# Folding the first pair's adjacency rows on GpSimd before VectorE's degree sums

**Profile.** The page is one execution under the profiler, slowest core; times in us unless marked ns, Lnnn a source line. Parts: engine busy times, 40 slices in busy tenths (PEclk is TensorE's granted clock), DMA queues, the critical chain, the costliest instruction groups (busy, mean ns, idle before and its releaser), DMA issues.

```text
span 472.8 us, 8406 instructions; the slowest of 8 cores (465.2 to 472.8 us)
## 1 busy us (share of the span) xinstructions
PE 441.7 (93%) x2978; PEld 363.8 (77%) x2978; DVE 347.3 (73%) x841; ACT 295.9 (63%) x621; POOL 123.7 (26%) x127
## 2 busy tenths in 40 slices
PE   7789999989999999999998899999999999999980
PEld 7577777767889877989887667777788976989770
DVE  5788889985668555587865998998565755577866
ACT  3458989884845228447564998997484336446552
POOL 1000400022744272020429360000368350010211
PEclk9798999999999999999998999999999999999995
DMA  7589768969900200005198697910700000000002
GB/s 174 173 206 305 211 170 224 228 147 304 334 2 1 68 0 1 0 2 202 19 244 212 150 207 227 259 67 2 231 16 1 0 1 0 1 1 1 1 0 89
DMA packets 29800, 52.98 MB, mean 112 GB/s; under 512 B 2032, under 2 KB 12400, under 8 KB 29680
## 3 DMA queue, kind: packets, MB, share of 16 engines
q1 hardware_dynamic: 29760, 52.45, 40.6%
HBM read 41.96 MB, written 14.68 MB: 120 GB/s over the span
## 4 chain that ended last, share of the span: by engine, by line
PE 80%; ACT 7%; DVE 6%; issue 4%; DMA 2%; SPq 0%; POOLq 0%; DVEq 0%; POOL 0%; ACTq 0%
PE bank L799 15%; PE bank L776 12%; PE bank L950 10%; PE bank L939 7%; PE bank L983 6%; PE bank L755 6%; PE bank L698 4%; PE bank L758 3%; PE bank L724 3%; PE bank L739 3%; PE bank L857 2%; PE bank L871 2%; PE bank L821 2%; DMA pT<-in_x_turned 2%; ACT probs L1210 2%
## 5 line engine op out<-in xcount | busy, mean ns | idle before, releaser
L1210 ACT ACTIVATE probs<-masked,nmax 128x512 f32<-128x512 f32 x128 | 91.9, 723 | 20.3 <-DVE nmax L1572 20.3
L1572 DVE CUSTOM_DVE_ANT_0 masked<-bank,mask 128x512 f32<-128x512 f32 x128 | 84.8, 680 | 11.9 <-PE bank L939 10.8
L950 PE MATMUL bank<-ident,probs 128*128 128x128 f32 x512 | 77.2, 275 | 2.8 <-ACT probs L1210 1.8
L950 PEld LDWEIGHTS bank<-ident,probs 128*128 128x128 f32 x512 | 62.4, 141 | 16.8 <-issue 5.3
L939 PE MATMUL bank<-stk 128*128 128x512 f32 x128 | 60.3, 477 | 4.8 <-DVE nmax L1572 2.4
L1454 DVE TENSOR_TENSOR hid_lo<-hid_z_cat,hid_hi 128x512 fp32r<-128x512 f32 x32 | 22.7, 710 | 32.0 <-ACT hid_z_cat L1115 31.7
L1202 ACT ACTIVATE pT<-bank 128x512 f32<-128x512 f32 x72 | 42.1, 590 | 2.8 <-PE bank L950 2.8
L1107 ACT ACTIVATE hid_hi<-hid_z_cat,vectors 128x512 fp32r<-128x512 f32 x32 | 23.1, 722 | 32.7 <-PE bank L799 32.0
L776 PE MATMUL bank<-stk,v_hi 128*128 128x512 f32 x128 | 41.4, 404 | 0.0
L1789 POOL COPY rexp<-rr 128x256 f32<-128x256 f32 x16 | 6.4, 401 | 127.3 <-DVE rr L1602 127.3
L1594 DVE COPY pT<-bank 128x512 f32<-128x512 f32 x56 | 38.3, 685 | 1.0 <-PE bank L950 1.0
(11 more groups left out here) (180 smaller groups left out, 1087.7 us busy)
## 6 DMA issues: line engine op xcount, KB each, us to landing
stk<-qk_parts SPq DMA_DIRECT2D x56, 256.0 KB, 6.4
qk_parts<-adjT_raw SPq DMA_DIRECT2D x8, 512.0 KB, 3.3
adjT_raw<-in_adj_turned SPq DMA_DIRECT2D x4, 1024.0 KB, 10.6
v_lo<-whole_V SPq DMA_DIRECT2D x4, 1024.0 KB, 10.5
qk_parts<-pT SPq DMA_DIRECT2D x6, 512.0 KB, 6.6
probs<-in_adj SPq DMA_DIRECT2D x2, 1024.0 KB, 13.7
pT<-in_adj SPq DMA_DIRECT2D x2, 1024.0 KB, 14.3
res<-in_x SPq DMA_DIRECT2D x4, 512.0 KB, 10.2
```

The lines of the kernel that those rows point to most:

```text
L950: last = pe.transpose(bank[:, k * P:(k + 1) * P], PR[:, t % PROBS, k * P:(k + 1) * P], ident[:, :])
L1210: act.activation(PR[:, i % PROBS, :], SM[:, i % MASKED, :], ACT.Exp, scale=-1.0, bias=NMAX[:, i % MASKED:i % MASKED + 1], accum_out=RS[:, ...
L1572: dve.tensor_tensor_reduce(SM[:, i % MASKED, :], banks[4 + i % SCORE_BANKS][:, :], MASK[s][:, b, :], -float(HD) ** -0.5, 3.0e38, ALU.add, ...
```

**Starting point.**

- time, median of 3 runs: 472.74 us (472.24 to 473.67)
- time of the profiled execution: 474.95 us
- its span, slowest core (core 6): 472.8 us
- spans of all cores: 465.2 to 472.8 us
- TensorE busy (PE): 441.7 us, 93%
- VectorE busy (DVE): 347.3 us, 73%
- ScalarE busy (ACT): 295.9 us, 63%
- GpSimd busy (POOL): 123.7 us, 26%
- chain that ended last: PE 80%, ACT 7%, DVE 6%, issue 4%

**Task.**

```python
# layer 0: attention of 8 heads under the adjacency mask
scores = jnp.einsum('bhqd,bhkd->bhqk', q, k) / np.float32(np.sqrt(HD))
scores = jnp.where(adj[:, None, :, :] > 0, scores, jnp.float32(NEG))
attn = jax.nn.softmax(scores, axis=-1)
...
# layer 3: degrees
d_out = jnp.sum(adj, axis=1)
d_in = jnp.sum(adj, axis=2)
s_out = jnp.where(d_out != 0, jax.lax.rsqrt(d_out), 0.0)
s_in = jnp.where(d_in != 0, jax.lax.rsqrt(d_in), 0.0)
A_norm = s_out[:, :, None] * adj * s_in[:, None, :]
```

**Patch.** GpSimd adds the right half of the adjacency rows to the left half, three times for each slot of the first pair: 512 columns become 256, 128 and 64. The result lies in the space of `AG`, which the attention writes later. VectorE sums the 64 columns; both of these sums now stand behind tile 9 of the first stream. The mask of slot 1 moves from tile 8 to tile 7, and the masks of the first pair wait for the loads themselves and no longer for the degree sums. ScalarE waits for the first fold of slot 0 before its first exponential, and for the first fold of slot 1 before a transposed tile is written over slot 1's rows. The second pair is as before but for its mask of slot 1, which also moves to tile 7.

```diff
-DEGREE_AT, MASK_AT = 5, 8
+DEGREE_AT, MASK_AT = 9, 7
+
+FOLDS = 3
...
+        FOLD = [AG[s][:, :, :].rearrange("p c (b d) -> p (c b) d", d=D) for s in SLOTS]
...
+                            if it == 1 and SET_TILES <= t < 2 * SET_TILES and j == 2:
+                                act.wait_ge(folded, FOLDS + 1)
...
                             act.wait_ge(*dve_max.at(it, i))
+                            if (it, i) == (1, 0):
+                                act.wait_ge(folded, 1)
...
                 def degree_in(it, s):
 
-                    dve.wait_ge(*adj_loaded[s].at(it, "adj"))
-
-                    if it > 0:
+                    if it == 0:
+                        dve.wait_ge(folded, FOLDS * (s + 1))
+                    else:
+                        dve.wait_ge(*adj_loaded[s].at(it, "adj"))
                         dve.wait_ge(*pool_deg.at(it, (s, 5)))
-                    dve.tensor_reduce(DEG[s][:, 1, :], ADJ[s], AX.X, ALU.add).then_inc(*dve_din.step(s))
+                    dve.tensor_reduce(DEG[s][:, 1, :], ADJ[s] if it else FOLD[s][:, :, 0:N >> FOLDS], AX.X, ALU.add).then_inc(*dve_din.step(s))
 
                 def make_mask(it, s):
 
 
-                    dve.wait_ge(*dve_din.at(it, s))
+                    dve.wait_ge(*(dve_din.at(it, s) if it else adj_loaded[s].at(0, "adj")))
                     dve.tensor_scalar(MASK[s][:, :, :], ADJ[s], 0.0, NEG, ALU.is_le, ALU.mult).then_inc(*dve_mask.step(s))
...
                 split_qkv(2)
-                degree_in(0, 0)
                 for w in range(2):
                     lo_part(0, 1, 0, w)
                 make_mask(0, 0)
...
                         elif i == DEGREE_AT:
-                            degree_in(0, 1)
+                            for s in SLOTS:
+                                degree_in(0, s)
                         if i == MASK_AT:
                             make_mask(it - 1, 1)
...
+                for s in SLOTS:
+                    pool.wait_ge(*adj_loaded[s].at(0, "adj"))
+                    for n in range(FOLDS):
+                        whole_rows, half = (FOLD if n else ADJ)[s], N >> n + 1
+                        if n:
+                            pool.wait_ge(folded, FOLDS * s + n)
+                        pool.tensor_tensor(FOLD[s][:, :, 0:half], whole_rows[:, :, 0:half], whole_rows[:, :, half:2 * half],
+                                           ALU.add).then_inc(folded, 1)
```

More of the change, by code:

```diff
@@ L311, in build @@
         sel_made = once("selection_made")
+        folded = once("first_adjacencies_folded")
         pe_sel = once("first_stack_in_psum")
```

**Outcome.** Change in run time: -0.43%.

| | before | after |
|---|---|---|
| time, median | 472.90 us | 471.44 us |
| ratio after to before | | 0.9957, 95% interval 0.9943 to 0.9972 |
| span of the profiled execution, slowest core | 472.8 us | 470.9 us (core 6) |
| VectorE busy | 347.3 us | 344.4 us |
| GpSimd busy | 123.7 us | 133.8 us |

What follows compares the result with a forecast made beforehand. VectorE was taken to set the pace at the start of the first pair's attention; its 1.6 us gain plus 1.1 us slack gave up to 2.7 us, about 1 us if the clock fell; 2.1 us was taken: 470.6 us, range 468.8 to 472.8.

Steps and rivals of the forecast that it cites:

- two cases, 2.7 us and about 1 us: First pair's attention: TensorE comes forward up to 2.7 us if its clock stays up; about 1 us if it falls again.
- Slot 0's sum ahead of the stream costs nothing.: Ahead of the first tiles: removing this 2.28 us sum frees nothing, as VectorE then idles 1.34 us for ScalarE.
- VectorE gains 1.6 us: First stream: 2.28 us removed at tile 5, two sums of about 0.35 us each added at tile 9.
- TensorE can come forward by more than VectorE gains, up to 2.7 us: First stream: VectorE had about 1.1 us of slack once TensorE ran slowly, so up to 2.7 us if the clock stays up.
- The earlier mask at tile 7 may open a new gap and bring the clock down.: At tile 7, the 1.22 us mask may open a gap; if the clock falls again, about 1 us is left.
- TensorE then ran from 36 to 40 us at a granted clock of 0.58 and 0.56: Behind slot 1's sum: TensorE idles 1.86 us, then runs at this clock; afterwards nearly always busy to about 90 us.
- The folds end near 26 us, before anything needs them.: GpSimd, idle 6 to 40 us: 8.7 us of folds for both slots end before the first exponential at 27.3 us.
- The strongest rival: Folds and VectorE's mask and splits disturb each other in SBUF; first tiles 2 to 3 us late, 474.5 us; chance of slower 0.07.

**Why the prediction was right.**

**The main cause.** The time fell from 472.9 to 471.4 us, ratio 0.9957 (0.9943 to 0.9972), because slot 1's degree sum, 2.28 us of VectorE between two score tiles, no longer stops TensorE. VectorE set the pace of the first tiles, and behind that sum TensorE waited 1.87 us. With the sums of both slots cut to 0.74 us together and put behind tile 9, this wait is gone. From the first masked tile to the second spread copy behind tile 17 a core needs 21.53 us instead of 23.83 us (medians of eight cores). These 2.3 us lie within the interval of the result, 1.3 to 2.7 us; the 0.3 us between 2.3 and 2.0 us is less than the cores differ by from there to the end.

**What was forecast was 470.6 us, a gain of 2.1 us, in a range of 468.8 to 472.8 us.** Measured were a median of 471.44 us and, by the ratio, 2.0 us. That the two gains agree to 0.1 us is partly luck: 2.1 us was a value chosen between two cases, 2.7 us and about 1 us, and neither came. The steps:

- *Slot 0's sum ahead of the stream costs nothing.* Right. With this sum put back in full the kernel took 471.1 us, ratio 0.9953 (0.9931 to 0.9975), and VectorE still waited for ScalarE behind it on five of eight cores, 1.17 us on one. On the three others a fold had held up VectorE just ahead of the sum, and the wait was used up.
- *VectorE gains 1.6 us: 2.28 us go, two sums of 0.35 us come.* Right. The two take 0.74 us together, so 1.54 us are gained. The first half of the stretch, up to the first spread copy, shows just that: 13.6 us on all eight cores before, 12.0 us on seven of them after.
- *TensorE can come forward by more than VectorE gains, up to 2.7 us, as VectorE had 1.1 us of slack.* The direction was right, the size too large. The slack is VectorE's wait for ScalarE ahead of tile 11; it was read off a core that had been at half clock, 1.08 us, and the change does not use it up: 0.30 us of it is left on every core. On that core the gain is 1.54 + 0.78 = 2.32 us by this sum and 2.36 us measured (23.88 to 21.52 us). On the two cores that ran at full clock both before and after, the wait was 0.78 us, and the gain is 1.54 + 0.48 = 2.02 us by the sum and as measured (23.57 to 21.55 us on one of them).
- *The earlier mask at tile 7 may open a new gap and bring the clock down.* It did not. In the profiled execution no core's granted clock fell between 30 and 50 us, where six of eight had had a stretch at half clock, 1.2 instead of 2.4 GHz. With the folds alone and sum and mask in their old places the clock stayed up there on all cores as well, so the shorter sum suffices for it.
- *TensorE then ran from 36 to 40 us at a granted clock of 0.58 and 0.56, and whether the clock stays up decides between 2.7 and 1 us.* The clock was a small part of the gain. The six cores with the fall had needed 23.77 to 23.95 us, the two without it 23.57 and 23.58 us: the fall cost 0.2 to 0.4 us, as VectorE was busy without a pause in that stretch and set the pace in any case. The same fall at another place is dear. With only the places changed and the full sum behind tile 9, two cores fell to half clock while VectorE was waiting for work (on one of them it was busy for 1.02 of 2.00 us), and they needed 24.02 and 24.30 us where the others needed 22.67 us, 1.4 and 1.6 us more.
- *The folds end near 26 us, before anything needs them.* The folds of 1024 elements took 2.37 us, and those of 512 and 256 took 1.28 and 0.73 us where VectorE did not hold them up, all as forecast. On the slowest core it did hold them up: the first pair took 2.41 us beside the split of a weight, the second 3.17 us beside the mask. What the two engines cost each other was no term of the sum. The folds ended at 27.4 us on this core. The sums stand at 38.6 us, so nothing waited.

**Which part did it.** With the folds alone, in the old places, the stretch takes 21.98 us: 1.85 of the 2.30 us. Against a core at full clock before (23.57 us) that is 1.59 us, close to the 1.54 us taken from VectorE; the rest is the fall of the clock. The new places bring the other 0.45 us. The new places alone, with the full sum, bring 0.9 us on cores that keep their clock, lose it again on those that don't, and show no gain in the whole time: ratio 0.9998 (0.9970 to 1.0026).

**The strongest rival.** It was that the folds and VectorE's own work disturb each other in SBUF and delay the first tiles by 2 to 3 us. The disturbance is there, the price is not. The first masked tile started at 24.1 to 27.0 us before (median of eight cores 26.4 us), at 25.6 to 27.5 us after (25.9 us), and at 24.2 to 27.6 us with the folds in place and sum and mask where they had been (25.4 us). A delay of 2 to 3 us would show in this; one of a few tenths would not. On core 5 after the change the mask of slot 0 took 2.34 us and not 1.22 us, as a fold had started 0.03 us ahead of it. First VectorE, then GpSimd:

```profile
24.07 2.34 DVE L1337 TENSOR_SCALAR mask<-probs 128x2048 bf16<-128x2048 f32 x1
26.55 0.69 DVE L1580 CUSTOM_DVE_ANT_0 masked<-bank,mask 128x512 f32<-128x512 f32 x1
```

```profile
24.04 2.97 POOL L1832 TENSOR_TENSOR ag<-ag 128x512 f32<-128x512 f32 x2
```

On other cores VectorE waits 0.6 us for TensorE ahead of the first tile, as on core 7 below, and on core 5 only 0.14 us; so of the 1.12 us that the mask lost, about half can have delayed the tile (estimate). A kernel with folds that cannot meet the mask was not tried.

```profile
23.82 1.22 DVE L1337 TENSOR_SCALAR mask<-probs 128x2048 bf16<-128x2048 f32 x1
25.65 0.69 DVE L1580 CUSTOM_DVE_ANT_0 masked<-bank,mask 128x512 f32<-128x512 f32 x1 [0.61 <-PE bank L943]
```

**What to carry to other kernels.**

The price of an instruction is that of the place in which it stands: of two equal sums of 2.28 us, the one in an engine that then waited for another was free, and the one between tiles of the engine that set the pace cost all it took. With 1.54 us taken away at that place, the stretch was 1.59 us shorter than it had been on a core at full clock. Before moving such work, look for the next wait behind it: the full sum moved by four tiles turned waits of 1.87 and 1.19 us into one of 2.04 us and, on two of eight cores, put a fall of TensorE's clock where it was dear. A gain of 2 us in 470 is better measured between two events of each core close around the change (here 21.5 against 23.8 us, equal on nearly all cores) than in the whole time.

**What the runs showed of the hardware.**

- VectorE and GpSimd block each other on some instructions and not on others. The split of a weight with both inputs in SBUF takes 0.68 us alone. In the changed kernel it took 1.79 us on core 0, where it started 0.04 us behind a pair of folds; the first fold of that pair has the 512 elements that take GpSimd 1.27 us alone. Where the split started first or together with this fold, it was the fold that lost: on core 7 both started at 18.90 us, the split took 0.68 us and the fold 1.82 us. The split that reads PSUM (L1308) took 0.75 us before and after, with folds beside it. The rows of core 0, VectorE and then GpSimd:

```profile
17.70 1.79 DVE L1322 TENSOR_TENSOR w_qkv_lo<-pT,wv_hi 128x512 fp32r<-128x512 f32 x1
20.65 0.75 DVE L1308 SCALAR_TENSOR_TENSOR pT<-bank,vectors,pT 128x512 fp32r<-128x512 f32 x1 [1.17 <-ACT pT L1055]
```

```profile
17.66 2.42 POOL L1832 TENSOR_TENSOR ag<-ag 128x512 f32<-128x512 f32 x2
```

Core 7, VectorE and then GpSimd:

```profile
18.90 0.68 DVE L1322 TENSOR_TENSOR w_qkv_lo<-pT,wv_hi 128x512 fp32r<-128x512 f32 x1
```

```profile
18.90 1.82 POOL L1832 TENSOR_TENSOR ag<-ag 128x512 f32<-128x512 f32 x1
```

- The extra 1.11 us of the split on core 0, and the 1.12 us of the mask on core 5, look like waiting for the rest of one GpSimd instruction of 1.28 us, not like running more slowly; beside a fold of 1024 elements (2.37 us) the split lost 2.1 us. The Trainium skill, page "SBUF — State Buffer", section "SBUF: two separate sides", states that the two engines share a pair of ports as an exclusive lock, held for a whole instruction, and that on VectorE's side it concerns instructions with two SBUF inputs or in a two-port mode. The trace agrees: 1.79 against 0.68 us with two SBUF inputs, no change at 0.75 us with a PSUM input. In which mode the mask, with one SBUF input, ran is not shown.
- A wait of TensorE of about 1.9 to 2.0 us was followed by a fall of its granted clock on some cores and not on others with the same program, in one execution of each kernel: six of eight behind the wait of 1.87 us, two of eight behind that of 2.04 us. Waits of 0.9 to 1.2 us in this stretch were followed by no fall in the changed kernel or in the two others with folds.
